# Self-attention of a decoder layer: scores in 32-row tiles, weighted values in 64-row tiles, V swapped by DMA after its split

### What does this kernel compute?

```python
x = layernorm(x + self_attention(x))               # 16 batches of 64 tokens, 512 wide, 32 heads of 16
x = layernorm(x + cross_attention(x, ctx, ctx))    # 32 query heads, 8 key/value heads of 128
x = layernorm(x + top2_of_8_experts(x))
# self_attention:
qkv = clip(x @ Wqkv.T, -8, 8);  q, k, v = split(qkv)
q, k = layernorm(q) * qw + qb, layernorm(k) * kw + kb
scores = einsum('bqhd,bkhd->bhqk', q, k) / 4 + slopes * rel     # causal
out = einsum('bhqk,bkhd->bqhd', softmax(scores), v) @ Wout.T
```

### What was edited?

Scores: each product over 128 rows becomes four over 32 rows (two heads) and 128 columns, into the four banks of one PSUM tensor, so K is spread over two heads instead of eight. All 24 groups of four are issued before one signal, and the next step's scores wait until the attention output of this step is gathered from the same four banks. V's high part is made by ACT and its low part by POOL, both whole (128x512); four DMAs then swap the halves of rows, where two swapped V before its split. The weighted values are made in products over 64 rows and 64 columns, two heads side by side. K's low part moves from DVE to POOL. The loop over steps is written out. The projections, the later units of weights and the K/V projection of cross-attention are placed elsewhere in the order.

```diff
         @block.sync
+            def swap_v(n):
+                sp.wait_ge(v_hi, n + 1)
+                sp.wait_ge(v_lo, n + 1)
+                for part in range(2):
+                    for h in range(2):
+                        sp.dma_start(v_st[h * S:(h + 1) * S, part, 1, :].bitcast(F32),
+                                     v_st[(1 - h) * S:(2 - h) * S, part, 0, :].bitcast(F32)).then_inc(v_swapped, 16)
...
         @block.tensor
-            def scores(i, cs):
...
+            def scores(i):
+                pe.wait_ge(qz_hi, i + 1)
+                pe.wait_ge(qz_lo, i + 1)
+                pe.wait_ge(kblk_hi, i + 1)
+                pe.wait_ge(kblk_lo, i + 1)
+                wait(pe, att_out, 2 * i)
+                for c in range(C):
                     for b in range(2):
-                        last = products(nc, SC[c % 2][:, :], [a[:, c, b, :] for a in qz],
-                                        [a[:, c, b, :, :] for a in kblk], start=(b == 0), stop=(b == 1))
-                    last.then_inc(scores_done, 1)
+                        for n, (lq, lk) in enumerate(((1, 0), (0, 1), (0, 0))):
+                            for r in range(4):
+                                rows = slice(32 * r, 32 * r + 32)
+                                last = nc.tensor.matmul(
+                                    SC[:, r, c * P:(c + 1) * P], qz[lq][rows, c, b, :],
+                                    kblk[lk][rows, c, b, :, :].rearrange("p h t -> p (h t)"),
+                                    start=(b == 0 and n == 0), stop=(b == 1 and n == 2))
+                last.then_inc(scores_done, 1)
...
                 for j in range(HPC // 2):
-                    cols = OY[c % 2][:, j * P:(j + 1) * P]
-                    v = v_pair[:, HPC // 2 * c + j, :, :, :, :]
-                    nc.tensor.matmul(cols, pt[1][:, c % 2, j, :], v, start=True, stop=False)
-                    last = nc.tensor.matmul(cols, pt[0][:, c % 2, j, :], v, start=False, stop=True)
+                    cols = slice((HPC // 2 * (c % 2) + j) * S, (HPC // 2 * (c % 2) + j + 1) * S)
+                    for part in (1, 0):
+                        for h in range(2):
+                            rows = slice(h * S, (h + 1) * S)
+                            head = HPC * c + 2 * j + h
+                            v = v_st[rows, :, :, head * HD:(head + 1) * HD].rearrange("p l x d -> p (l x) d")
+                            last = nc.tensor.matmul(SC[:, 2 * h + c // 2, cols], pt[part][rows, c % 2, j, :], v,
+                                                    start=(part == 1), stop=(part == 0))
...
         @block.scalar
+            def split_v(n):
+                act.wait_ge(clipped, 3 * n + 3)
                 wait(act, pv_done, 4 * n)
-                for b in range(2):
-                    for h in range(2):
-                        last = nc.scalar.activation(v_place(0, b, h), v_heads(b, h), ACT.Copy)
-                last.then_inc(v_hi, 1)
+                nc.scalar.activation(v_st[:, 0, 0, :], v_tok[:, n % 2, :], ACT.Copy).then_inc(v_hi, 1)
...
         @block.vector
-            def k_lo(n):
-                dve.wait_ge(k_hi, n + 1)
-                wait(dve, kblk_lo, 4 * n)
-                nc.vector.tensor_tensor(k_col[1], qk_col[:, 1, :, :], k_col[0].bitcast(F32),
-                                        ALU.subtract).then_inc(k_split, 1)
-
-            def spread_v(n):
-                dve.wait_ge(v_hi, n + 1)
-                for b in range(2):
-                    for h in range(2):
-                        last = nc.vector.tensor_tensor(v_place(1, b, h), v_heads(b, h),
-                                                       v_place(0, b, h).bitcast(F32), ALU.subtract)
-                last.then_inc(v_lo, 1)
...
+            def step(i):
+                one, two = i + 1 < NT, i + 2 < NT
+                mask(i, 0)
                 row_max_of(i, 0)
-                if before:
+                if i > 0:
                     att_lo(i - 1)
...
+                mask(i, 1)
                 row_max_of(i, 1)
...
                 if two:
                     clip_q(i + 2)
+                if i > 0:
+                    add_out(i - 1)
+                sums(i, 0)
...
+                probs_lo(i, 0)
+                probs_lo(i, 1)
                 sums(i, 1)
                 invert(i)
                 if two:
+                    clip_k(i + 2)
                     chain = Chain(dve, step_n, STEPS_N * i)
                     stats(i + 2, chain)
                     rsqrt_start(nc, chain, mv[:, :, 1], rstd[:]).then_inc(guessed, 1)
...
+                probs_lo(i, 2)
                 gather(i, 0)
...
                 probs_lo(i, 3)
                 if two:
                     norm(i + 2)
...
+                gather(i, 1)
+                if two:
+                    clip_v(i + 2)
...
         def _(pool):
+            def split_k(n):
+                pool.wait_ge(k_hi, n + 1)
+                wait(pool, kblk_lo, n)
+                nc.gpsimd.tensor_tensor(k_col[1], qk_col[:, 1, :, :], k_col[0].bitcast(F32),
+                                        ALU.subtract).then_inc(k_split, 1)
...
+            def split_v(n):
+                pool.wait_ge(v_hi, n + 1)
+                nc.gpsimd.tensor_tensor(v_st[:, 1, 0, :], v_tok[:, n % 2, :], v_st[:, 0, 0, :].bitcast(F32),
+                                        ALU.subtract).then_inc(v_lo, 1)
```

More of the change, by code:

```diff
@@ L180, in self_attention @@
         LATER = range(2 * C + 2 + HG)
-        BANKS = R + SC
         EARLY = range(NT - 2)
+        KV = range(C + 2)
         def later_unit(part, m):
@@ L192, in weight, with half, load_x, load_later @@
             return (wqkv, n) if n < 3 * C else (wout, n - 3 * C)
+        def half(f):
+            return slice(f * NH // 2, (f + 1) * NH // 2)
         @block.sync
         def _(sp):
-            sp.dma_start(xt_raw, x_cols[0]).then_inc(xt_in, 16)
+            def load_x(n):
+                wait(sp, xt_hi, n)
+                wait(sp, xt_lo, n)
+                sp.dma_start(xt_raw, x_cols[n]).then_inc(xt_in, 16)
+            def swap_v(n):
[5 more added lines that the diff above has]
+                                     v_st[(1 - h) * S:(2 - h) * S, part, 0, :].bitcast(F32)).then_inc(v_swapped, 16)
+            def load_later(m):
+                src = (ctx_cols[m, 0] if m < C else w_kv[0, m - C] if m < C + 2 else
+                       ctx_cols[m - C - 2, 1] if m < 2 * C + 2 else w_q[0, m - 2 * C - 2])
+                sp.dma_start(raw[:, m % SLOTS, :], src).then_inc(raw_in[m % SLOTS], 16)
+            load_x(0)
             for n in range(NU):
@@ L228, in _ @@
                 load_later(m)
[L229 to L232, removed]
+            swap_v(0)
+            for n in range(1, NT):
+                if n + 2 < NT:
+                    load_x(n + 2)
+                swap_v(n)
             for m in LATER[SLOTS:]:
@@ L238, in _, with project @@
         def _(pe):
[L239 to L249, removed]
+            def project(n, j, cs=range(C)):
+                if 0 in cs:
+                    pe.wait_ge(xt_hi, n + 1)
+                    pe.wait_ge(xt_lo, n + 1)
+                    if j == 0:
+                        wait(pe, clipped, 3 * n)
+                    elif j == 1:
+                        wait(pe, y_added, n - 2)
+                        wait(pe, clipped, 3 * n - 1)
+                    else:
+                        pe.wait_ge(clipped, 3 * n + 1)
+                for c in cs:
+                    if n == 0:
+                        unit = C * j + c
+                        pe.wait_ge(w_lo[unit % 2], unit // 2 + 1)
+                    last = products(nc, R[j % 2][:, :], [a[:, n % 2, c, :] for a in xt],
+                                    [a[:, C * j + c, :] for a in wqkv], start=(c == 0), stop=(c == C - 1))
+                if C - 1 in cs:
                     last.then_inc(qkv_done, 1)
@@ L318, in project_out @@
                 pe.wait_ge(ot_lo, i + 1)
-                pe.wait_ge(att_out, 4 * i + 4)
+                if i < NT - 2:
+                    pe.wait_ge(clipped, 3 * i + 8)
+                elif i == NT - 1:
+                    pe.wait_ge(nt.lo, NT - 2)
                 for c in range(C):
-                    last = products(nc, Y[:, :], [a[:, c, :] for a in ot], [a[:, c, :] for a in wout],
+                    last = products(nc, R[1][:, :], [a[:, c, :] for a in ot], [a[:, c, :] for a in wout],
                                     start=(c == 0), stop=(c == C - 1))
@@ L327, in project_kv @@
                 pe.wait_ge(later_lo, C + j + 1)
-                pe.wait_ge(nt.lo, 3 + j)
+                pe.wait_ge((clipped, y_added)[j], (3 * NT, NT - 1)[j])
                 for c in range(C):
-                    last = products(nc, SC[j][:, :], [a[:, j, c * DK:(c + 1) * DK] for a in top["wkv"]],
+                    last = products(nc, R[j][:, :], [a[:, j, c * DK:(c + 1) * DK] for a in top["wkv"]],
```

(255 more changed lines are left out.)

102 lines of the change are left out of this document (35 added, 67 removed).

### Where does the old version spend its time?

How to read it: one execution, slowest core, us unless ns; L and a number is a source line. 1 busy time by engine, 2 the same in 40 slices (tenths; PEclk the granted TensorE clock), 3 DMA queues, 4 the chain that set the end, 5 groups by cost and what they waited for, 6 DMA issues and landing times. The chain is left out here.

```text
span 1025.7 us, 13964 instructions
## 1 busy us (share of the span) xinstructions
PE 959.5 (94%) x4736; PEld 781.3 (76%) x4736; DVE 583.2 (57%) x967; ACT 449.2 (44%) x832; POOL 376.5 (37%) x333
## 2 busy tenths in 40 slices
PE   5699988978999999999999999999999799999994
PEld 3578777766788888888888888888888677888883
DVE  7888999899444443444344433434443666555556
ACT  5566555567353353243434533433444314333423
POOL 6566666646234321340242223303412312222322
PEclk8999999979999999999999999999999899999998
DMA  6500000002112110120120111101102040211002
GB/s 225 186 21 21 20 20 20 11 11 62 53 42 63 29 55 21 41 53 9 41 61 0 59 43 41 41 20 41 51 0 83 1 167 6 77 42 41 0 0 82
DMA packets 24255, 47.69 MB, mean 46 GB/s; under 512 B 3232, under 2 KB 3232, under 8 KB 23840
## 3 DMA queue, kind: packets, MB, share of 16 engines
q1 hardware_dynamic: 24224, 47.29, 14.7%
HBM read 43.09 MB, written 2.10 MB: 44 GB/s over the span
## 5 line engine op out<-in xcount | busy, mean ns | idle before, releaser
L1252 DVE TENSOR_TENSOR q_lo<-cR,q_hi 128x512 fp32r<-128x512 f32 x64 | 44.3, 692 | 134.0 <-ACT q_hi L1159 134.0
L1376 POOL TENSOR_TENSOR c_probs<-c_probs,c_mx 128x1024 f32<-128x1024 f32 x16 | 30.5, 1904 | 218.7 <-DVE c_mx L1291 218.7
L59 PE MATMUL cR<-wd_hi,c_ot_lo 128*128 128x512 f32 x256 | 102.3, 400 | 0.0
L59 PE MATMUL eF<-big_hi,x_cols_lo 128*128 128x512 f32 x256 | 99.9, 390 | 1.1 <-PEq L907 1.1
L61 PE MATMUL cR<-wd_hi,c_ot_hi 128*128 128x512 f32 x256 | 100.7, 393 | 0.0
L60 PE MATMUL cR<-wd_lo,c_ot_hi 128*128 128x512 f32 x256 | 100.2, 392 | 0.0
L59 PE MATMUL cR<-x_cols_hi,big_lo 128*128 128x512 f32 x256 | 100.0, 391 | 0.0
L61 PE MATMUL cR<-x_cols_hi,big_hi 128*128 128x512 f32 x256 | 100.0, 391 | 0.0
L1159 ACT ACTIVATE q_hi<-cR 128x512 fp32r<-128x512 f32 x64 | 38.3, 598 | 140.3 <-PE cR L61 140.3
L60 PE MATMUL eF<-big_lo,x_cols_hi 128*128 128x512 f32 x256 | 99.6, 389 | 0.0
L61 PE MATMUL eF<-big_hi,x_cols_hi 128*128 128x512 f32 x256 | 99.6, 389 | 0.0
(11 more groups left out here) (217 smaller groups left out, 2417.6 us busy)
## 6 DMA issues: line engine op xcount, KB each, us to landing
raw<-in_w_q SPq DMA_DIRECT2D x32, 256.0 KB, 2.8
raw<-in_w_d SPq DMA_DIRECT2D x32, 256.0 KB, 2.8
raw<-in_w_e SPq DMA_DIRECT2D x8, 1024.0 KB, 5.5
raw<-in_w_kv SPq DMA_DIRECT2D x16, 256.0 KB, 2.8
raw<-in_w_qkv SPq DMA_DIRECT2D x12, 256.0 KB, 4.3
v_cols<-in_x_cols SPq DMA_DIRECT2D x8, 256.0 KB, 2.7
v_tok<-v_tok SPq DMA_DIRECT2D x16, 128.0 KB, 2.3
x_tok<-in_x_rows SPq DMA_DIRECT2D x1, 2048.0 KB, 8.1
```

What stands on the lines that cost most here:

```text
L59: nc.tensor.matmul(out, ll, rh, start=start, stop=False)
L1252: return nc.vector.tensor_tensor(dst, src, hi.bitcast(F32), ALU.subtract).then_inc(done, 1)
L1376: nc.gpsimd.tensor_tensor(v2, v2, mx[:].unsqueeze(2).broadcast_to([P, 4 * TH, S]), ALU.subtract).then_inc(shifted, 1)
```

### How fast was the old version?

| | us |
|---|---|
| time, median of 3 (lowest to highest) | 1026.74 (1026.11 to 1029.08) |
| span of the profiled execution | 1025.7 |
| PE busy | 959.5 (94%) |
| DVE busy | 583.2 (57%) |
| ACT busy | 449.2 (44%) |
| POOL busy | 376.5 (37%) |

### Faster or slower?

Run time stayed within half a per cent, up by 0.34%.

The changed kernel takes 1031.23 us (median of 10 runs, 1029.62 to 1033.54) against 1027.88 us; the ratio is 1.0034, with a 95% interval of 1.0024 to 1.0043. The profiled executions span 1029.8 and 1025.7 us, 4.1 us apart. Cross-attention starts 4.2 us later (268.6 for 264.4 us) and nothing changes behind it, so the whole difference lies in self-attention.

| stretch | before, us | after, us | difference | forecast |
|---|---|---|---|---|
| start to the first mask | 41.07 | 38.85 | -2.2 | -4 |
| first six steps | 162.27 | 160.48 | -1.8 | -16 |
| seventh step | 28.39 | 34.10 | +5.7 | -2.7 |
| last mask to cross-attention | 32.67 | 35.17 | +2.5 | +3 |

The account below looks back on a forecast made before the run. The prediction took DVE, closely followed by TensorE, to bound the self-attention steps. From 1026.7 us it took 19 for seven periods and 4 for the prologue and added 3 for the tail: 1007 us, range 987 to 1027.

Parts of the forecast that it names:

- DVE is what bounds a step, closely followed by TensorE: Self-attention steps: of a 27.1 us period DVE is busy 25.4 us and TensorE 24.3 to 25.0 us.
- DVE loses 5.0 us of work and keeps 20.4 us: DVE per self-attention step: V's four low parts (2.98 us) and K's low part (2.02 us) go, leaving 20.4 us.
- A group of tiles takes 0.06 us, so the scores take 1.4 us, with gaps 2: Scores on TensorE: tiles run side by side, 24 groups at about 0.06 us, 2 us with gaps, against 5.6 us.
- The weighted values stay near 2 us: TensorE in each self-attention step: the products for the weighted values keep a time near 2 us.
- Waits add 4 us, so a step takes 24.4 us: DVE per step: 2 us idle for the next scores, 2 us for the probabilities' high parts, added to 20.4 us.
- The clock stays full: TensorE in self-attention: times were taken at a full clock, with no cost set for a lower one.
- Seven periods, all alike: Self-attention: each of seven periods shortens by 2.7 us, 19 us in all.
- Prologue -4, tail +3: Prologue loses K's eightfold spreading and V's padding, some 4 us; tail has more low parts for POOL, some 3 us back.
- one way to the slower side: Scores: at 0.058 us per tile, 96 take 5.6 us, exposed; period about 28 us, time 1032 us; slower 0.11.

### Why was the prediction wrong?

**The main cause.** The change does take DVE's work down, from 25.0 to 19.9 us a step, but it turns a step into a chain: all scores, then mask, softmax, weighted values, gather, and only then the next scores, since scores and outputs share four PSUM banks. The scores, which used to lie under DVE's work, now lie open (2.4 us of DVE's time at full clock). In that chain TensorE waits, and its granted clock drops to half for part of most steps. In the third and the seventh step the scores themselves ran at half clock (DVE idled 4.9 and 5.7 us for them); in the fourth and the fifth the work behind them began at half clock, and the wait for the clip of Q grew from 1.3 to 2.4 and 2.7 us. The changed kernel takes 1031.2 us; with unused matmuls put into TensorE's waits, and nothing else altered, it takes 1019.4 us, faster than the 1027.9 us before. Beside this stands one order in the seventh step: with the second gather put ahead of the layer-norm statistics the kernel takes 1025.6 us, 5.6 us less. Of the 24 us between the forecast of 1007 us and the 1031.2 us measured, the clock is 11.8, this order 5.6, waits beyond the forecast at full clock 6 (1.0 us in each of six steps) and the prologue 1.8; these add up to 25 us, roughly the whole.

Step by step:

- *DVE is what bounds a step, closely followed by TensorE.* Right before. After, no engine's sum of work is: K's low part put back on DVE left the time at 1031.2 us, and more matmuls on TensorE made it fall.
- *DVE loses 5.0 us of work and keeps 20.4 us.* It lost 5.1 us and kept 19.9 us. But the 2.02 us of K's low part was a subtraction that started 0.4 us behind one of GpSimd's 1.9 us passes; put back elsewhere in the step it took 0.68 us.
- *A group of tiles takes 0.06 us, so the scores take 1.4 us, with gaps 2.* The 0.06 us was half of what a pair with 256 columns takes, but the price did not fall with the columns. A group takes 0.11 us, the time that one full-height matmul of 128 columns already took in the kernel before. So the scores take 2.7 us instead of 5.6 (24 times 0.232), a factor of 2.1. The Trainium skill, TensorEngine Tiling (Array Packing), section Theoretical Speedup, has up to 4 times for 32 rows; the trace stays well under that, with 2.1 from one matmul of 512 columns to a group with 128.
- *The weighted values stay near 2 us.* They take 3.5 us, and took 3.5 us before: 32 pairs at 0.11 us, where 32 full-height matmuls of 128 columns had followed each other at 0.11 us too. Half the columns bought nothing, and the 2 us was wrong for both kernels.
- *Waits add 4 us, so a step takes 24.4 us.* This is the step that failed. The waits are 5.5 us at full clock and 6.8 us in an ordinary step of the kernel as changed: 2.6 for the scores, 2.7 for the clip of Q behind the transposes (1.3 at full clock), 0.8 for the norm and 0.6 for the high parts of the probabilities. The sum had 2 us for the scores and 2 us for the high parts, which took a third of that. It had nothing for the norm and nothing for the clip of Q, though the clip's wait stood in the code and the changed kernel has the transposes of Q behind two projections. At full clock a step takes 25.4 us, 1.0 over the forecast; the waits are 1.5 over, and 0.5 less work on DVE than forecast hides part of it.
- *The clock stays full.* The forecast took this for granted from two windows with a clock of 1.00, though other steps had less (0.74 in the seventh); it named no price for the clock. After the change the third step had 0.78 and took 30.3 us, the seventh had 0.64, and the sixth, with 1.00, took 24.4 us. Keeping the clock up with unused matmuls was worth 11.8 us, 8.0 of them in the first six steps. With the transposes of Q alone moved forward, the wait for them went, yet the kernel still took 1029.2 us: the clock fell to 0.80 to 0.82 in four steps. With the same move, the gather's, and the unused matmuls, it takes 1012.9 us and a step 24.7 us. That this is near the 24.4 forecast is luck, as its waits are others: 2.4 us for the scores, 0.8 for the norm, 0.7 for the output projection and 0.5 for the high parts. The Trainium skill, TensorE: Matmul & The Clock Gate, section HAM oscillation, tells of a kernel whose short bursts of matmuls between waits for data let the clock fall in every turn of its loop, and advises a loop order that keeps TensorE at full clock; the runs agree: 0.78 to 0.97 in the second to fifth step with the waits open, 1.00 with them filled.
- *Seven periods, all alike.* The seventh is not: DVE has 8 us of statistics in it, and the change put the gather that frees the banks behind them. TensorE waited 7.7 us and then made the scores at half clock, 5.1 us, so the step went from 28.4 to 34.1 us.
- *Prologue -4, tail +3.* The prologue gave 2.2 us. The tail cost 2.5 us, but the reason given, low parts left for GpSimd, is not shown: ACT makes eight high parts of later weights (4.25 us) ahead of the last transposed output, TensorE waits 5.3 us for it and runs the last projection at half clock. With the unused matmuls in the steps ahead, 2.7 us came back (a clock of 0.89 for 0.81 in this stretch); the order on ACT itself was not tried.

The prediction named one way to the slower side: if every tile cost 0.058 us, the scores would take 5.6 us, all exposed, and the kernel 1032 us. It had the right shape (scores exposed, DVE idle), but its nearly right time is luck, as its reason did not hold: the four tiles of a group took 0.11 us and not 0.23. The clock and the order of the seventh step did the rest.

### What carries over to other kernels?

When a change takes work from the busiest engine, redo the step as a chain with each buffer's release in it, and look at the odd steps (first, last but one) by themselves. If the chain leaves TensorE waiting, price what stands open behind the wait at half clock too; here the scores' 2.7 us became 5.1 in two steps. An order that removes a wait can pay little until the clock is held, so test it with the waits filled before giving it up. Before a smaller matmul is priced by its columns, look in the trace for one that is as small: the 128-column matmuls of the kernel before had the price that the forecast halved.

### What did the runs show of the hardware?

- A group of tiles had one price here at full clock, 0.11 us, for two of 64 rows with 64 columns and for four of 32 rows with 128 columns alike. A single full-height matmul of 128 columns took as long, and so did two tiles of 64 rows with 256 columns. Each of these had a weight load of its own.
- Unused matmuls (87 over seven steps) made the kernel 11.8 us faster; the granted clock of the second to fifth step went from 0.78 to 0.97 up to 1.00.
- Small DVE operations took up to seven times as long beside GpSimd's passes. In the seventh step of the changed kernel 6-column operations took 1.19 us, about one GpSimd pass (1.24 us), while GpSimd subtracted 128x512 blocks without a gap, and 0.17 us once it stopped; four of them took 3.7 us more than that, on the path to the gather. It mattered which engine started first: a DVE subtraction of 128x512 that started 0.4 us behind a GpSimd pass took 2.02 us; one that started 0.2 us ahead of it took 0.68 us, and the GpSimd pass 2.28 us for 1.9.

```profile
221.12 1.19 DVE L67 TENSOR_SCALAR ln_rstd<-ln_mv 128x6 int32<-128x6 int32 x1
222.34 1.18 DVE L74 TENSOR_TENSOR ln_tmp<-ln_rstd 128x6 f32<-128x6 f32 x1
223.56 1.19 DVE L75 SCALAR_TENSOR_TENSOR ln_tmp<-ln_tmp,ln_mv 128x6 f32<-128x6 f32 x1
224.78 0.17 DVE L76 SCALAR_TENSOR_TENSOR ln_rstd<-ln_tmp,ln_rstd 128x6 f32<-128x6 f32 x1
```

```profile
217.32 4.96 POOL L742 TENSOR_TENSOR big_lo<-raw,big_hi 128x512 fp32r<-128x512 f32 x4 [4.37 <-ACT big_hi L449]
222.21 2.51 POOL L742 TENSOR_TENSOR wkv_lo<-raw,wkv_hi 128x512 fp32r<-128x512 f32 x2
```
